# Scores and probability-times-value products of two heads on halves of the TensorE array, with the result turned back in a shared PSUM bank

## What was changed

The scores no longer use the folded matrix. Q and K of two neighbouring heads are projected as one 128-row tile each (wq_t, wk_t), and the scores of the two heads contract 64 rows each, one on the upper and one on the lower row half of the array, into the two S banks. The probability-times-value product takes v as the weights and the turned probabilities as the moving operand, so the result comes out transposed, one head on each column half; oT holds it, and a new step "face" turns it back in bank X with four transposes for each four heads, and ScalarE copies it to attn. PTs has three buffers in place of two. The scores of two heads are formed once in two slots, at the end of an even slot, and the row maximum moves from head i+2 to head i+1. The table of slots is rewritten throughout.

```diff
-        m_qk = sb("m_qk", [P, H, DM])
+        wq_t = sb("wq_t", [P, H // 2, P])
+        wk_t = sb("wk_t", [P, H // 2, P])
...
-        PTs = sb("PTs", [P, 2, 2, L])
+        PTs = sb("PTs", [P, 3, 2, L])
+        oT = sb("oT", [P, 2, L])
...
+        plan(6.5, ("A2b", "face", 1, 0))
+        plan(11.5, ("A2b", "face", 1, 1))
...
+                elif name == "face":
+                    s, part = a
+                    fill(b, s_oa, lag, 4 * s + part + 1)
+                    pe.wait_ge(s_ot.sem, s_ot.at(k, 4 * s + part + 1))
+                    for it in range(2):
+                        for n in range(2):
+                            last = nc.tensor.transpose(X[:, it * L + n * P:it * L + (n + 1) * P], oT[:, n, it * P:(it + 1) * P], ident)
+                    last.then_inc(s_of.sem, 1)
...
-                for j in range(2):
-                    last = nc.tensor.matmul(Q[:, j * L:(j + 1) * L], m_qk[:, h + j, :], hT2[:, s * L:(s + 1) * L],
+                for j, w in enumerate((wq_t, wk_t)):
+                    last = nc.tensor.matmul(Q[:, j * L:(j + 1) * L], w[:, a, :], hT2[:, s * L:(s + 1) * L],
                                             start=True, stop=True)
...
-            def scores(k, i):
-                s = i // H
-                pe.wait_ge(s_qs.sem, s_qs.at(k, i // 2 + 1))
-                pe.wait_ge(s_ex.sem, s_ex.at(k, i - 1))
+            def scores(k, n):
+
+                pe.wait_ge(s_qs.sem, s_qs.at(k, n + 1))
+                pe.wait_ge(s_ex.sem, s_ex.at(k, 2 * n))
                 for it in range(2):
-                    last = nc.tensor.matmul(S[i % 2][:, it * L:(it + 1) * L], qs[:, i // 2 % 2, i % 2, it * P:(it + 1) * P],
-                                            hT2[:, s * L:(s + 1) * L], start=True, stop=True)
-                last.then_inc(s_sc.sem, 1)
+                    for e in range(2):
+                        rows = slice(e * DH, (e + 1) * DH)
+                        last = nc.tensor.matmul(S[e][:, it * L:(it + 1) * L], qs[rows, n % 2, 0, it * P:(it + 1) * P],
+                                                qs[rows, n % 2, 1, :], start=True, stop=True)
+                        if it:
+                            last.then_inc(s_sc.sem, 1)
...
-                pe.wait_ge(s_pt.sem, s_pt.at(k, i + 1))
-                for it in range(2):
-                    for jt in range(2):
-                        o = ((h % 4) * 2 + it) * DH
-                        last = nc.tensor.matmul(O[:, o:o + DH], PTs[:, i % 2, jt, it * P:(it + 1) * P],
-                                                v[:, s, jt * H + h, :], start=(jt == 0), stop=(jt == 1))
-                last.then_inc(s_pv.sem, 1)
+                if n % 2 == 0:
+                    pe.wait_ge(s_ot.sem, s_ot.at(k, n // 2))
+                pe.wait_ge(s_pt.sem, s_pt.at(k, 2 * n + 2))
+                for jt in range(2):
+                    for e in range(2):
+                        last = nc.tensor.matmul(O[e * DH:(e + 1) * DH, n % 2 * L:(n % 2 + 1) * L], v[:, s, jt * H + 2 * pair + e, :],
+                                                PTs[:, (2 * n + e) % 3, jt, :], start=(jt == 0), stop=(jt == 1))
+                last.then_inc(s_pv.sem, 2)
...
                     if is_pair(k):
                         turn_probs(k, n)
-                    if is_pair(k2):
-                        scores(k2, n2)
                     for stage, *a in steps("tensor", i):
                         if has(stage, b):
                             step(b, stage, *a)
-                    if is_pair(kp):
-                        attend(kp, np_)
+                    if np_ % 2 == 0 and is_pair(kp):
+                        attend(kp, np_ // 2)
                     if n4 % 2 == 0 and is_pair(k4):
                         project_q(k4, n4 // 2)
+                    if n2 % 2 == 0 and is_pair(k2):
+                        scores(k2, n2 // 2)
...
             def copy_attn(k, n):
-                s, part = divmod(n, 4)
                 act.wait_ge(s_pv.sem, s_pv.at(k, 4 * n + 4))
-                act.wait_ge(s_aw[part % 2].sem, s_aw[part % 2].at(k, 32 * s + 16 * (part // 2)))
-                nc.scalar.activation(attn[:, part % 2, :, :].rearrange("p b (h d) -> p b h d", h=4),
-                                     O[:, :].rearrange("p (h b d) -> p b h d", h=4, b=2), ACT.Copy).then_inc(s_oa.sem, 1)
+                act.wait_ge(s_of.sem, s_of.at(k, n))
+                nc.scalar.activation(oT[:, :, :].rearrange("p n i -> p (n i)"), O[:, :], ACT.Copy).then_inc(s_ot.sem, 1)
...
-                    k2, n2 = head(b, i + 2)
-                    if is_pair(k2):
-                        row_max(k2, n2)
+                    k1, n1 = head(b, i + 1)
+                    if is_pair(k1):
+                        row_max(k1, n1)
```

More of the change, by code:

```diff
@@ L248, in plan @@
                     PLAN[e].append((at.get(e, time), step))
[L250 to L255, removed]
+        plan(0.5, ("M2", "gate"), sync=0.0)
+        plan(2.0, ("M1", "start"))
+        plan(2.5, ("M2", "project"))
+        plan(4.0, ("M2", "residual"), sync=1.0, gpsimd=1.5)
+        plan(5.5, ("M2", "scale"))
@@ L256, in build @@
+        plan(4.5, ("M2", "transpose"), scalar=5.0)
         plan(0.0, ("A2a", "attn", 0))
         plan(0.0, ("A2a", "store", 0, 3))
[L258 to L265, removed]
@@ L328, in build @@
[L328 to L336, removed]
+        plan(1.0, ("A2a", "read", 0))
+        plan(1.5, ("A2a", "spread", 0))
@@ new lines, in build @@
+        plan(8.5, ("A2a", "z", 0, 0))
+        plan(10.0, ("A2a", "z", 0, 1))
+        plan(10.5, ("A2a", "z", 0, 2))
+        plan(11.0, ("A2a", "z", 0, 3))
+        plan(13.5, ("A2a", "out", 0), vector=14.0, sync=17.5)
+        plan(5.5, ("A0", "gates", 0))
+        plan(6.0, ("A0", "gates", 1), scalar=6.5)
+        plan(7.5, ("A0", "rank", 1))
+        plan(8.5, ("A0", "rank", 2))
+        plan(8.5, ("A0", "rank", 3))
+        plan(9.0, ("A0", "rank", 4))
+        plan(10.0, ("A0", "rank", 5))
@@ new lines, in build @@
+        plan(11.0, ("A0", "rank", 6))
+        plan(11.0, ("A0", "rank", 7))
+        plan(13.0, ("A0", "top2"), scalar=12.0)
+        plan(7.0, ("A0", "values", 0))
+        plan(4.0, ("A0", "keep", 0))
+        plan(7.5, ("A0", "values", 1), scalar=8.0)
+        plan(5.5, ("A0", "keep", 1))
+        plan(9.5, ("A0", "values", 2))
+        plan(8.5, ("A0", "keep", 2))
+        plan(9.5, ("A0", "values", 3))
+        plan(8.5, ("A0", "keep", 3))
+        plan(13.5, ("A0", "turn"))
+        plan(11.0, ("A0", "refetch"))
@@ new lines, in build @@
+        plan(13.5, ("A0", "spread", 0))
+        plan(14.0, ("A0", "mix", 0))
+        plan(11.5, ("A0", "put", 0))
+        plan(14.0, ("A0", "spread", 1))
+        plan(14.5, ("A0", "mix", 1))
+        plan(11.5, ("A0", "put", 1))
+        plan(14.5, ("A0", "spread", 2))
+        plan(15.5, ("A0", "mix", 2))
+        plan(11.5, ("A0", "put", 2))
+        plan(15.5, ("A0", "spread", 3))
+        plan(16.0, ("A0", "mix", 3), scalar=15.5)
+        plan(13.0, ("A0", "put", 3))
+        plan(15.5, ("A0", "spread", 4))
@@ new lines, in build @@
+        plan(16.0, ("A0", "mix", 4))
+        plan(14.5, ("A0", "put", 4))
+        plan(16.5, ("A0", "spread", 5))
+        plan(17.0, ("A0", "mix", 5))
+        plan(19.5, ("A0", "put", 5))
+        plan(18.5, ("A0", "spread", 6))
+        plan(17.0, ("A0", "mix", 6), scalar=18.5)
+        plan(17.0, ("A0", "put", 6))
+        plan(18.5, ("A0", "spread", 7))
+        plan(18.5, ("A0", "mix", 7), scalar=19.0)
+        plan(21.0, ("A0", "put", 7))
+        plan(14.0, ("A0", "fetch", 0))
+        plan(28.5, ("A0", "fetch", 1))
@@ new lines, in build @@
+        plan(19.0, ("M0", "norm"), sync=14.5, gpsimd=20.0)
+        plan(20.5, ("M0", "scale"))
+        plan(20.0, ("M0", "transpose"), scalar=20.5)
+        plan(19.5, ("A2b", "attn", 1), sync=24.5)
+        plan(30.0, ("A2c", "store", 0, 0))
+        plan(28.5, ("A2c", "store", 0, 1))
+        plan(31.5, ("A2c", "store", 0, 2))
+        plan(8.5, ("A2b", "store", 1, 0))
+        plan(17.0, ("A2b", "store", 1, 1))
+        plan(13.5, ("A2b", "store", 1, 2))
+        plan(19.5, ("A2b", "store", 1, 3))
@@ new lines, in build @@
+        plan(21.5, ("A2b", "read", 1))
+        plan(21.5, ("A2b", "spread", 1))
+        plan(23.5, ("A2b", "z", 1, 0), scalar=24.5)
+        plan(21.0, ("M0", "project", 0))
+        plan(25.5, ("A2b", "z", 1, 1), scalar=26.0)
+        plan(24.5, ("M0", "project", 1))
+        plan(27.0, ("A2b", "z", 1, 2))
+        plan(27.5, ("A2b", "z", 1, 3), scalar=28.5)
+        plan(28.5, ("A2b", "out", 1), vector=30.0, sync=29.0)
+        plan(22.5, ("M0", "conv", 0), scalar=24.0)
+        plan(24.5, ("M0", "silu", 0))
@@ L379, in build @@
-        plan(28.5, ("M1", "times_c", 13))
+        plan(5.5, ("M1", "chunk", 0), scalar=4.0, sync=0.0)
+        plan(7.0, ("M1", "times_c", 0))
+        plan(9.0, ("M1", "sum", 0))
+        plan(6.5, ("M1", "chunk", 1), scalar=4.0)
```

(63 more changed lines are left out.)

148 lines of the change are left out of this document (34 added, 114 removed).

## What the kernel has to compute

```python
q = einsum('btc,hdc->bhtd', x, Wq)          # H = 16 heads, d = 64, c = 128
k = einsum('btc,hdc->bhtd', x, Wk)
scores = einsum('bhid,bhjd->bhij', q * 64 ** -0.5, k)   # 256 x 256 for each head
probs = softmax(scores, axis=-1)
attn = einsum('bhij,bhjd->bihd', probs, v)  # 256 x 64 for each head
...
res = einsum('bthe,bthd,efd->bthf', mask_o, attn, Wo)
```

## Baseline

| | before |
|---|---|
| time, median of three runs | 1499.07 us (1497.51 to 1502.63) |
| profiled execution, its own time | 1504.85 us |
| its span in the trace | 1503.1 us |
| mean granted TensorE clock, share of full speed | 0.953 |
| TensorE matmuls (PE) busy | 1371.3 us, 91% of the span |
| TensorE weight loads (PEld) busy | 1064.4 us, 71% |
| VectorE (DVE) busy | 1134.4 us, 75% |
| ScalarE (ACT) busy | 893.6 us, 59% |
| PE share of the chain that ended last | 71% |

### One profiled run, no edit

One profiled execution on the slowest core, in us unless ns is written; L12 is line 12 of the kernel. 1 busy time (PEld: TensorE's weight loads), 2 busy tenths in 40 slices (PEclk: granted clock), 3 DMA queues, 4 the chain that ended last, 5 costly groups with the idle time before them and its releaser, 6 DMA issues.

```text
span 1503.1 us, 25262 instructions
## 1 busy us (share of the span) xinstructions
PE 1371.3 (91%) x8219; PEld 1064.4 (71%) x8219; DVE 1134.4 (75%) x1395; ACT 893.6 (59%) x2158; POOL 22.4 (1%) x20
## 2 busy tenths in 40 slices
PE   2657689999999999999998999999999999999994
PEld 1312267778877787768876787768877788889894
DVE  3498898888887889688887889688887887664321
ACT  1434337765766567665767567665767566566661
POOL 0000000000000000000000000000000000000000
PEclk9987689999999999999999999999999999999995
DMA  3231372545735473535635473535635472536422
GB/s 81 86 113 47 126 140 85 121 129 114 164 90 132 113 157 106 106 128 123 150 93 130 113 160 102 106 129 124 149 94 128 113 158 97 104 71 129 89 36 53
DMA packets 242733, 168.70 MB, mean 112 GB/s; under 512 B 175280, under 2 KB 212384, under 8 KB 242592
## 3 DMA queue, kind: packets, MB, share of 16 engines
q1 hardware_dynamic: 242592, 166.92, 46.9%
HBM read 120.21 MB, written 46.68 MB: 111 GB/s over the span
## 4 chain that ended last, share of the span: by engine, by line
PE 71%; DVE 9%; issue 7%; DMA 6%; ACT 4%; SPq 3%; DVEq 0%; ACTq 0%; POOL 0%
PE O L739 12%; PE S L716 12%; PE Y L635 11%; PE X L676 7%; PE PT L725 6%; PE Q L707 6%; PE X L686 5%; PE X L695 4%; DMA Bb<-bc_rows 3%; DVE bx L1078 3%; PE X L614 2%; DVE bx L1089 2%; PE X L668 1%; PE X L625 1%; DMA attn_rows<-attn 1%
## 5 line engine op out<-in xcount | busy, mean ns | idle before, releaser
L915 ACT ACTIVATE Pm<-S,nmax 128x256 f32<-128x256 f32 x512 | 236.1, 468 | 118.0 <-DVE nmax L1205 116.9
L739 PEld LDWEIGHTS O<-v,PTs 128*128 128x128 f32 x2048 | 269.6, 194 | 49.5 <-issue 37.7
L1082 DVE TENSOR_TENSOR_SCAN bx<-dA,bx 128x1024 f32<-128x1024 f32 x128 | 293.4, 2292 | 13.5 <-DVE bx L1078 0.5
L1205 DVE TENSOR_REDUCE nmax<-S 128x2 f32<-128x512 f32 x256 | 174.7, 682 | 166.2 <-PE S L716 166.1
L635 PE MATMUL Y<-bx,cst 128*128 128x512 f32 x512 | 259.6, 638 | 26.9 <-DVE bx L1089 26.9
L716 PE MATMUL S<-hT,qs 128*128 128x256 f32 x1024 | 266.7, 383 | 0.0
L739 PE MATMUL O<-v,PTs 128*128 128x64 f32 x2048 | 264.4, 273 | 0.7 <-DMA v<-mixed_rows 0.7
L635 PEld LDWEIGHTS Y<-bx,cst 128*128 128x128 f32 x512 | 98.2, 201 | 133.4 <-issue 90.3
L854 ACT ACTIVATE dA<-dt,a_neg 128x510 f32<-128x510 f32 x256 | 166.8, 711 | 40.7 <-DVE bx L1082 34.7
L922 ACT ACTIVATE PTs<-PT 128x512 f32<-128x512 f32 x256 | 152.9, 597 | 58.6 <-PE PT L725 58.6
L716 PEld LDWEIGHTS S<-hT,qs 128*128 128x128 f32 x1024 | 176.9, 193 | 13.6
(11 more groups left out here) (122 smaller groups left out, 1263.4 us busy)
## 6 DMA issues: line engine op xcount, KB each, us to landing
Bb<-bc_rows SPq DMA_DIRECT2D x64, 512.0 KB, 4.5
Cb<-bc_rows SPq DMA_DIRECT2D x64, 512.0 KB, 4.6
mixed_rows<-V SPq DMA_DIRECT2D x64, 256.0 KB, 2.6
v<-mixed_rows SPq DMA_DIRECT2D x64, 256.0 KB, 5.4
attn_rows<-attn SPq DMA_DIRECT2D x64, 256.0 KB, 4.0
A2b<-attn_rows SPq DMA_DIRECT2D x64, 256.0 KB, 5.6
proj_rows<-V SPq DMA_DIRECT2D x32, 256.0 KB, 4.1
P<-proj_rows SPq DMA_DIRECT2D x32, 256.0 KB, 6.7
```

What stands on the lines that cost most here:

```text
L739: last = nc.tensor.matmul(O[:, o:o + DH], PTs[:, i % 2, jt, it * P:(it + 1) * P], v[:, s, jt * H + h, :], start=(jt == 0), stop=(jt == 1))
L915: last = nc.scalar.activation(Pm[:, i % 2, it, :], S[i % 2][:, it * L:(it + 1) * L], ACT.Exp, bias=nmax[:, i % 2, it:it + 1], accum_out=ls ...
L1082: nc.vector.tensor_tensor_scan(flat, dA[:, c % 2].rearrange("p j s t -> p (j s t)"), flat, 0.0, ALU.mult, ALU.add).then_inc(s_scan.sem, 1)
L1205: nc.vector.tensor_reduce(nmax[:, i % 2, :], S[i % 2][:, :].rearrange("p (i j) -> p i j", i=2), AX.X, ALU.max, negate=True).then_inc(s_mx. ...
```

## A guess before measuring

TensorE was taken to bound the kernel: it loses 198 us and gains 84, 114 less, of which three quarters, about 85 us, reach the end, giving 1415 us, range 1345 to 1490.

## Measured

Run time went up by 2.7%.

The kernel with the change takes 1539.8 us (median of 4, 1536.39 to 1542.69) against 1498.29 us for the kernel before beside it: a ratio of 1.0272, with a 95% interval of 1.0241 to 1.0303. It is slower by 2.7%.

The account below looks back on a forecast made before the run.

Parts of the forecast that it names:

- That TensorE sets the pace before: Steady stretch of the kernel before: TensorE bounds it, its matmuls busy 183.65 of 188 us, VectorE 157.54, ScalarE 125.45.
- The saving of the halves, 100 and 98 us: Scores and attend on array halves: overlap takes about 100 us from the scores and 98 from the attend.
- five units of time for eight: Groups of eight matmul instructions on halves: only second and first instructions of neighbours overlap, under in-order issue.
- What is added, 39 us of turning back and 45 us of refills: TensorE: 256 added transposes at 154 ns, 39 us; some four pipeline refills per head pair, up to 63, taken as 45.
- I take three quarters: Whole kernel: of 114 us less on TensorE, about 85 us reach the end, as the engines run nearly in lockstep.
- The end stretch, where little was to be won: Last 187 us, VectorE work 64.71 us: the chain of scores, row maximum and exponentials leaves little to win.
- The rival named in the prediction, halves that do not overlap, 1570 us: Scores and attend: no overlap, TensorE gains 84 us, loses nothing, about 1570 us; chance of slower 0.15.

## Afterwards

### Why the prediction was wrong

**The main cause.** The change takes 77 us of work off TensorE and makes TensorE wait 115 us longer (132 to 247 us idle). Of those, 52 us stand before the turns of the probabilities, whose one bank PT ScalarE has yet to copy out, and 61 us before the steps through the shared bank X. In X, 37 of the 61 us are waits for a step of ScalarE (49 to 87 us) and 17 for a result of VectorE (25 to 42 us). A loss of this size needs no work on halves: the old arithmetic under the new table of slots, with the later row maximum and the second copy on ScalarE, did nothing on halves, kept TensorE busy 1382 us, and took 1552.4 us against 1500.5 us for the kernel before beside it. What makes the waits is shown for much of the end of the run (the scores of two heads taken at once), and is open for the steady passes.

**That TensorE sets the pace before.** Right. It was busy 183.65 of 188 us in a steady stretch (564 to 752 us), and the chain of waits there leaves it for long only between 620.8 and 657.0 us, for ScalarE, transfers and VectorE.

**The saving of the halves, 100 and 98 us.** Right in effect, wrong in its mechanism. The prediction held that in-order issue lets only half the instructions overlap, five units of time for eight. In the trace the eight instructions of two heads start in pairs 7 ns apart (737.082 and 737.089 us) and the pairs 215 ns apart, after a first gap of 320 ns, so all of them overlap: four units in place of eight, and a refill on top. The chain of waits charges the scores of two heads 1.06 us in place of 1.73, and the attend 1.01 in place of 1.68; times 128 that is 86 us each, a little less than forecast. This bears out the Trainium skill, "TensorEngine Tiling (Array Packing)", Key Properties, that tiles work in parallel.

**What is added, 39 us of turning back and 45 us of refills.** The turning back is 40.0 us. The refill shows in groups whose work did not change: the projection, between two groups on halves, takes 1.06 us for two heads in place of 0.92 (and 0.87 where it was moved behind the turn, which uses the whole array), the turn behind the scores 0.59 in place of 0.44. The Trainium skill, "TensorEngine Tiling (Array Packing)", Key Properties, says that a change of mode drains the array; the trace agrees, at about 0.15 us a change. The saving on TensorE is 77 us, not 114. A part of the difference is in work that is the same: the mix of the values rose from 123.4 to 135.3 us and the input projection from 36.7 to 44.1 us, while the projection of the values fell from 43.9 to 37.2 us. The clock has a share in the rises. The mean granted clock fell from 0.953 to 0.926, and in every steady pass of the kernel after one input projection ran at the lower of the two levels or close to it (1.80 to 2.08 us for two instructions, from 379 to 1230 us). These costs only make the saving smaller; TensorE still has less to do than before, so the loss is in its waits.

**The step that failed: "I take three quarters".** The prediction took 114 us off TensorE's work, saw that the engines would run nearly in lockstep, and let that eat a quarter of the saving. No row priced the quarter, and the sum had no term for longer waits of TensorE. They ate one and a half times the saving: 115 us of waits against 77 us of work. In the steady passes nothing was gained (168.6 us a pass before, 170.4 after). The time of a pass shows no clear relation to TensorE's work any more: eleven kernels, the one before among them, with TensorE busy from 1256 to 1382 us in all, had passes of 168.5 to 176.0 us, though they differ in more than that work. A saving on TensorE shortens a pass only as far as TensorE finds its next bank copied out and its next operand there. In the kernel before it nearly always did (4.35 us idle of 188 in the steady stretch); in the kernel after it was idle for 16.8 of the same 188 us.

**The end stretch, where little was to be won.** The end stretch runs from the gate multiply of the eighth and last pair of sequences to the end of the run; attention and its output mix are what is left there. It took 206 us before and 236 us after, so 30 of the 38 us were lost in it, and for some 16 to 20 of them the cause is shown. The scores of two heads fill both score banks at once, so the next scores wait until both heads have passed VectorE and ScalarE; a round of two heads takes 6.67 us in place of 5.2. With the projection moved out of that round it took 5.60 us, as computed beforehand, and the stretch fell from 236 to 220 us; with a third score bank it was 216 us, and with scores on the whole array, at equal work, 221 us head by head against 245 us for two heads together. In the whole time that last pair of kernels differs by 40 us (1550.0 and 1590.5 us). The first two gained nothing in the whole time (1540.6 and 1556.8 us against 1539.8), since their steady passes grew to 172.5 and 175.7 us.

**The rival named in the prediction, halves that do not overlap, 1570 us.** Its direction came true and its mechanism did not: the halves do overlap (1.06 us in place of 1.73). Its time has no working either; 84 us more on 1499 would be 1583.

**What stays open.** How the loss in the steady passes divides among the new table, the later row maximum, the attend gathered into every second slot, ScalarE's second copy and the lower clock after waits. Undoing the halves under the new table left a loss of 52 us, and putting the attend's halves alone under the old table brought one of 43 us. The two share the second copy, which was not timed alone. But their added waits differ, so each may have a cause of its own. In the first, 30 of 36 us are before bank X, and a steady part of them is new in every pass: the new table puts TensorE's transpose of the normalised rows ahead of VectorE's scaling that makes them, and TensorE waits there 2.2 to 2.3 us a pass (1.8 to 1.9 us in the kernel after, and after the first pair none in the kernel before). In the second that wait is absent, and 27 of 63 us are before the turns, the rest before X. That a better table for the changed arithmetic exists was not tried.

### What to carry to other kernels

When one engine is busy 98% of a steady stretch, the other engines' waits look free, and they are what the saved time meets first. Before work is taken off such an engine, go through the single buffers that it fills in turn (here one bank for the turns and one for all planned steps) and ask what it will do while each of them is copied out; work that is removed or moved is also the work that had hidden waits (moving the scores ahead of the attend and the projection turned a wait of 2.4 us into one of 51.8 us). In a table of steps, check for each step that what it reads is planned ahead of it on the other engine. An operation that fills both halves of a double buffer at once turns it into a single one, and the length of that ring (6.67 us here, against 5.2 us of work before) can be added up from rows beforehand. The Trainium skill, "TensorEngine Tiling (Array Packing)", PSUM Bottleneck, warns that tiling speeds up TensorE but not the copying out of PSUM; the waits for ScalarE's copies in the kernel after agree with that (47.5 us before the turns, where there were 3.9).

### What was not expected of the hardware

- Matmuls on two row halves start 7 ns apart, both instructions of a float32 matmul included: eight instructions of 256 columns run in 1.06 us where eight on the whole array take 1.73 us.
- Changing between the whole array and halves cost about 0.15 us each time, seen in neighbours whose work did not change (projection 0.92 to 1.06 us, turn 0.44 to 0.59 us).
- Two short waits in a row were followed by a lower clock. In the chain of waits of the kernel after, TensorE waits twice for the copy out of X (the copies are 0.61 us each, the waits 0.76 and 0.77 us), and the input projection and the attend that follow take 2.07 and 1.91 us; an attend takes 1.01 us elsewhere:

```profile
887.61 2.01 PE X L687 x16
...
889.64 0.61 ACT V L921
...
890.36 2.01 PE X L687 x16
...
892.47 0.61 ACT V L921
...
893.12 2.07 PE X L625 x2
895.19 1.91 PE O L762 x8
```

The windows view of the same kernel has the granted clock there, 0.74 and 0.58 where full speed is 1.00, and 0.50 from 893 to 897 us:

```profile
890.00:895.00 5.00, 3.87 (x18) 2.36 (x18) 4.40 (x3) 2.68 (x8) 0.00 (x0) 0.74 0.59 169
895.00:900.00 5.00, 5.00 (x21) 2.69 (x20) 0.69 (x1) 1.68 (x3) 0.00 (x0) 0.58 1.39 164
893.00:897.00 4.00, 3.88 (x10) 1.27 (x10) 2.19 (x2) 0.67 (x2) 0.00 (x0) 0.50 1.06 155
```

The attend in the last two windows ran at about half of its usual pace (1.91 against 1.01 us), at the lower of the two levels, 1.2 GHz in place of 2.4. It is no single case: an input projection took 2.07 or 2.08 us at the same place of the pass at 379, 722, 1063 and 1230 us too, and in the steady passes of the kernel before none did. Here the waits cost more than their own length. Whether a pass would be shorter without the slow stretch was not run.
